# The order of the attention's steps: both output steps of a half side by side

**Profiler page.** The page is one execution under the profiler, slowest core; times in us unless marked ns, Lnnn a source line. Parts: engine busy times, 40 slices in busy tenths (PEclk is TensorE's granted clock), DMA queues, the critical chain, the costliest instruction groups (busy, mean ns, idle before and its releaser), DMA issues.

```text
span 458.9 us, 9830 instructions
## 1 busy us (share of the span) xinstructions
PE 429.2 (94%) x3738; PEld 379.4 (83%) x3738; DVE 298.7 (65%) x540; ACT 262.2 (57%) x691; POOL 233.5 (51%) x176
## 2 busy tenths in 40 slices
...
GB/s 234 353 121 36 35 50 67 36 70 54 77 0 14 116 3 24 90 14 109 10 2 1 59 25 4 51 53 1 31 60 62 89 113 120 106 97 121 87 52 46
...
## 3 DMA queue, kind: packets, MB, share of 16 engines
...
q10 hardware_dynamic: 256, 0.39, 0.3%
...
## 4 chain that ended last, share of the span: by engine, by line
PE 82%; DVE 10%; ACT 3%; issue 2%; DMA 2%; SPq 0%; DVEq 0%; ACTq 0%
PE bank L1014 52%; PE bank L1156 8%; PE bank L1213 7%; PE bank L1174 7%; PE bank L1186 3%; DMA lora_raw<-in_lora_pairs 2%; PE bank L1033 1%; PE bank L1140 1%; PE bank L1203 1%; DVE q_t L762 1%; DVE res L746 1%; PE bank L1044 1%; DVE rot L728 1%; DVE small L698 0%; PE bank L1115 0%
## 5 line engine op out<-in xcount | busy, mean ns | idle before, releaser
L1014 PE MATMUL bank<-hi_t,w_hi 128*128 128x512 f32 x240 | 97.9, 408 | 3.3 <-DVE lo_t L839 1.4
L1014 PE MATMUL bank<-lo_t,w_hi 128*128 128x512 f32 x240 | 94.8, 395 | 0.0
L1014 PE MATMUL bank<-hi_t,w_lo 128*128 128x512 f32 x240 | 94.6, 394 | 0.0
L480 POOL TENSOR_TENSOR w_lo<-w_raw,w_hi 128x640 fp32r<-128x640 f32 x28 | 44.0, 1572 | 68.3 <-ACT w_hi L642 68.3
L1014 PEld LDWEIGHTS bank<-hi_t,w_hi 128*128 128x128 f32 x240 | 45.8, 191 | 13.0 <-issue 5.2
L586 ACT ACTIVATE probs<-probs,neg_max 128x128 f32<-128x128 f32 x128 | 49.7, 393 | 11.6 <-DVE neg_max L925 11.5
L1014 PEld LDWEIGHTS bank<-hi_t,w_lo 128*128 128x128 f32 x240 | 45.5, 190 | 10.8
L1014 PEld LDWEIGHTS bank<-lo_t,w_hi 128*128 128x128 f32 x240 | 45.9, 191 | 7.2
L423 POOL TENSOR_TENSOR w_lo<-w_raw,w_hi 128x512 fp32r<-128x512 f32 x24 | 31.0, 1296 | 26.5 <-ACT w_hi L523 26.4
L485 POOL TENSOR_TENSOR wo_lo<-wo_raw,wo_hi 128x256 fp32r<-128x256 f32 x28 | 30.7, 1098 | 26.6 <-ACT wo_hi L649 26.6
L600 ACT ACTIVATE probs<-probs,row_inv 128x128 f32<-128x128 f32 x128 | 40.5, 391 | 5.6 <-DVE row_inv L932 5.2
...
## 6 DMA issues: line engine op xcount, KB each, us to landing
...
```

Of the source, the lines that this page charges most:

```text
L480: pool.tensor_tensor(out=w_lo[:, 0, n % 2, 0:UPW], in0=raw_up(n), in1=w_hi[:, 0, n % 2, 0:UPW].bitcast(f32), op=ALU.subtract).then_inc(up_ ...
L1014: last = pe.matmul(dst, lhs(a, at), rhs(b, at), start=n == 1, stop=n == 3 * len(contraction), **more)
```

**Timings so far.**

- time, median of 3 (range): 460.47 us (459.85 to 461.49)
- the profiled execution's own time: 460.7 us, span 458.9 us
- TensorE matmuls busy: 429.2 us (94%)
- VectorE, ScalarE, GpSimd busy: 298.7, 262.2, 233.5 us
- share of the chain that ended last on TensorE: 82%
- TensorE busy from 50 to 304 us: 253.7 of 254 us
- TensorE busy from 304 to 324 us: 15.8 of 20 us

**Task.**

```python
h = _layernorm(x) * (1 + ca) + sa
x = x + ga * attn(h)          # RMS norm, LoRA projections, RoPE, 64-wide causal window, output projection
h = _layernorm(x) * (1 + cb) + sb
x = x + gb * moe(h)           # 8 experts of 176, top 2, and a shared one of 352
# in attn:
scores = jnp.einsum('bhqd,bhkd->bhqk', Q, K) / math.sqrt(DH)
attn = jax.nn.softmax(scores + mask[None, None], axis=-1)
out = jnp.einsum('bhqk,bhkd->bhqd', attn, V)
```

**Patch.** The lists of all engines are in another order; no step is added or taken away, and the code of the steps is the same. In TensorE's list the two output steps of a half stand next to each other 16 times (1 time before), mostly with a score step behind them; before, the score step mostly stood between the two. The lists of the other engines follow, and the end of the attention is ordered anew.

```diff
 PE_ORDER = schedule("""
-    Q0.0 Q1.0 G0.1 G1.1 V0.0 V1.0 Q2.0 Q3.0 Q4.0 Q5.0 Q6.0 Q7.0 Q0.1 G2.1 S0.0 Q1.1 Q2.1
-    S1.0 V2.0 V3.0 P0.0 T0.0 V0.1 Q3.1 V1.1 T1.0 Q4.1 Q5.1 O0.0 Q6.1 P0.1 O1.0 S0.1 G0.2
-    W0.0 G1.2 Q7.1 V2.1 T2.0 Q0.2 W1.0 G2.2 T3.0 Q1.2 O2.0 S1.1 O3.0 G0.3 V3.1 Q2.2 Q3.2
...
-    V2.6 V3.6 O0.6 S0.7 O1.6 P0.7 Q5.7 Q6.7 W0.6 Q7.7 T3.6 W1.6 V0.7 O2.6 T0.7 O3.6 S1.7
-    V1.7 T1.7 W2.6 O0.7 W3.6 O1.7 V2.7 T2.7 V3.7 W0.7 T3.7 W1.7 O2.7 O3.7 W2.7 Z0.8 Z1.8
+    Q0.0 Q1.0 G0.1 G1.1 V0.0 V1.0 Q2.0 Q3.0 Q4.0 Q5.0 Q6.0 G2.1 S0.0 V2.0 Q7.0 Q0.1 Q1.1
+    V3.0 T0.0 P0.0 S1.0 Q2.1 Q3.1 T1.0 V0.1 G0.2 O0.0 O1.0 S0.1 P0.1 Q4.1 V1.1 W0.0 G1.2
+    Q5.1 Q6.1 W1.0 G2.2 V2.1 T2.0 Q7.1 V3.1 T3.0 Q0.2 O2.0 O3.0 S1.1 G0.3 T0.1 V0.2 T1.1
...
+    W3.5 O0.6 O1.6 S0.7 T2.6 Q6.7 W0.6 T3.6 V3.6 Q7.7 W1.6 P0.7 T0.7 O2.6 O3.6 S1.7 T1.7
+    V0.7 W2.6 V1.7 W3.6 O0.7 O1.7 T2.7 V2.7 W0.7 T3.7 W1.7 V3.7 O2.7 O3.7 Z0.8 W2.7 Z1.8
     W3.7 FU0.8 LG0.8 Z2.8 FU1.8 FU2.8 Z3.8 FD0.8 LG1.8 GG0.8 FD1.8 FU3.8 FD2.8 FU4.8 FU5.8 GG1.8 FD3.8
...
 ACT_ORDER = schedule("""
...
-    E3.7 O2.7 O3.7 X0.7 X1.7 T2.7 V2.7 V3.7 DH0.8 DH1.8 T3.7 X2.7 X3.7 ZR0.8 ZK0.8 ZK1.8 ZH0.8
+    V1.7 E3.7 DH0.8 O3.7 X0.7 X1.7 T2.7 DH1.8 V2.7 T3.7 V3.7 ZR0.8 X2.7 X3.7 ZK0.8 ZH0.8 ZK1.8
...
 DVE_ORDER = schedule("""
...
-    W1.7 ZV0.8 XL2.7 XL3.7 ZN0.8 W2.7 ZL0.8 ZL1.8 W3.7 ZV1.8 ZN1.8 LG0.8 FM0.8 ZL2.8 FL0.8 GA0.8 GA1.8
+    W1.7 ZV0.8 ZN0.8 XL2.7 XL3.7 ZL0.8 W2.7 ZL1.8 W3.7 ZV1.8 ZN1.8 LG0.8 FM0.8 ZL2.8 FL0.8 GA0.8 GA1.8
...
 POOL_ORDER = schedule("""
-    QB0.0 GL0.1 GL1.1 QB1.0 QB2.0 QB3.0 GL2.1 QB0.1 PG0.0 GT0.2 QB1.1 PL0.0 QB2.1 PG0.1 PL0.1 GL0.2 GL1.2
+    QB0.0 GL0.1 GL1.1 QB1.0 QB2.0 GL2.1 QB3.0 QB0.1 GT0.2 PG0.0 QB1.1 PL0.0 PG0.1 GL0.2 PL0.1 GL1.2 QB2.1
...
```

More of the change, by code:

```diff
@@ L51 @@
 PE_ORDER = schedule("""
-    Q0.0 Q1.0 G0.1 G1.1 V0.0 V1.0 Q2.0 Q3.0 Q4.0 Q5.0 Q6.0 Q7.0 Q0.1 G2.1 S0.0 Q1.1 Q2.1
-    S1.0 V2.0 V3.0 P0.0 T0.0 V0.1 Q3.1 V1.1 T1.0 Q4.1 Q5.1 O0.0 Q6.1 P0.1 O1.0 S0.1 G0.2
-    W0.0 G1.2 Q7.1 V2.1 T2.0 Q0.2 W1.0 G2.2 T3.0 Q1.2 O2.0 S1.1 O3.0 G0.3 V3.1 Q2.2 Q3.2
-    T0.1 Q4.2 W2.0 Q5.2 T1.1 V0.2 P0.2 W3.0 G1.3 Q6.2 T2.1 Q7.2 G2.3 O0.1 S0.2 O1.1 Q0.3
-    Q1.3 W0.1 Q2.3 T3.1 V1.2 Q3.3 O2.1 S1.2 O3.1 V2.2 T0.2 Q4.3 T1.2 V3.2 W1.1 G0.4 Q5.3
-    V0.3 W2.1 G1.4 P0.3 O0.2 S0.3 O1.2 Q6.3 W3.1 V1.3 T2.2 Q7.3 W0.2 G2.4 Q0.4 T3.2 Q1.4
@@ L58 @@
[L58 to L63, removed]
@@ L64 @@
-    V2.6 V3.6 O0.6 S0.7 O1.6 P0.7 Q5.7 Q6.7 W0.6 Q7.7 T3.6 W1.6 V0.7 O2.6 T0.7 O3.6 S1.7
-    V1.7 T1.7 W2.6 O0.7 W3.6 O1.7 V2.7 T2.7 V3.7 W0.7 T3.7 W1.7 O2.7 O3.7 W2.7 Z0.8 Z1.8
+    Q0.0 Q1.0 G0.1 G1.1 V0.0 V1.0 Q2.0 Q3.0 Q4.0 Q5.0 Q6.0 G2.1 S0.0 V2.0 Q7.0 Q0.1 Q1.1
+    V3.0 T0.0 P0.0 S1.0 Q2.1 Q3.1 T1.0 V0.1 G0.2 O0.0 O1.0 S0.1 P0.1 Q4.1 V1.1 W0.0 G1.2
+    Q5.1 Q6.1 W1.0 G2.2 V2.1 T2.0 Q7.1 V3.1 T3.0 Q0.2 O2.0 O3.0 S1.1 G0.3 T0.1 V0.2 T1.1
+    Q1.2 G1.3 O0.1 O1.1 Q2.2 V1.2 T2.1 Q3.2 P0.2 W2.0 Q4.2 G2.3 W3.0 T3.1 V2.2 Q5.2 G0.4
@@ new lines @@
+    O2.1 O3.1 S0.2 Q6.2 W0.1 Q7.2 Q0.3 W1.1 V3.2 Q1.3 P0.3 W2.1 Q2.3 Q3.3 T0.2 Q4.3 T1.2
+    Q5.3 W3.1 G1.4 Q6.3 O0.2 O1.2 S1.2 V0.3 Q7.3 W0.2 Q0.4 S0.3 G2.4 Q1.4 T2.2 Q2.4 Q3.4
+    T3.2 W1.2 G0.5 O2.2 O3.2 S1.3 G1.5 V1.3 T0.3 Q4.4 W2.2 P0.4 V2.3 V3.3 Q5.4 G2.5 W3.2
+    Q6.4 T1.3 Q7.4 O0.3 O1.3 S0.4 G0.6 V0.4 T2.3 Q0.5 W0.3 G1.6 Q1.5 T3.3 Q2.5 W1.3 Q3.5
+    T0.4 O2.3 O3.3 S1.4 Q4.5 W2.3 T1.4 V1.4 P0.5 W3.3 Q5.5 T2.4 G2.6 O0.4 O1.4 S0.5 V2.4
+    W0.4 Q6.5 Q7.5 T3.4 W1.4 Q0.6 Q1.6 T0.5 V3.4 V0.5 Q2.6 V1.5 O2.4 O3.4 S1.5 Q3.6 Q4.6
@@ L66 @@
+    T1.5 V2.5 G0.7 W2.4 Q5.6 O0.5 O1.5 V3.5 Q6.6 Q7.6 T2.5 V0.6 G1.7 W3.4 T3.5 V1.6 G2.7
+    S0.6 W0.5 V2.6 Q0.7 Q1.7 T0.6 Q2.7 P0.6 W1.5 O2.5 O3.5 S1.6 Q3.7 W2.5 T1.6 Q4.7 Q5.7
+    W3.5 O0.6 O1.6 S0.7 T2.6 Q6.7 W0.6 T3.6 V3.6 Q7.7 W1.6 P0.7 T0.7 O2.6 O3.6 S1.7 T1.7
+    V0.7 W2.6 V1.7 W3.6 O0.7 O1.7 T2.7 V2.7 W0.7 T3.7 W1.7 V3.7 O2.7 O3.7 Z0.8 W2.7 Z1.8
     W3.7 FU0.8 LG0.8 Z2.8 FU1.8 FU2.8 Z3.8 FD0.8 LG1.8 GG0.8 FD1.8 FU3.8 FD2.8 FU4.8 FU5.8 GG1.8 FD3.8
-    FD4.8 FU6.8 FD5.8 FU7.8 FU8.8 FD6.8 FU9.8 FD7.8 FU10.8 FD8.8 FU11.8 FD9.8 FU12.8 FD10.8 FU13.8 FD11.8 FU14.8
+    FU6.8 FD4.8 FU7.8 FD5.8 FU8.8 FD6.8 FU9.8 FD7.8 FU10.8 FD8.8 FU11.8 FD9.8 FU12.8 FD10.8 FU13.8 FD11.8 FU14.8
@@ L72 @@
 ACT_ORDER = schedule("""
[L73 to L83, removed]
-    E3.7 O2.7 O3.7 X0.7 X1.7 T2.7 V2.7 V3.7 DH0.8 DH1.8 T3.7 X2.7 X3.7 ZR0.8 ZK0.8 ZK1.8 ZH0.8
+    GH0.1 GH1.1 V0.0 V1.0 GH2.1 V2.0 E0.0 E1.0 O0.0 O1.0 V3.0 T0.0 GR0.2 E2.0 T1.0 PH0.0 V0.1
@@ new lines @@
+    E3.0 O2.0 O3.0 X0.0 X1.0 GH0.2 PH0.1 V1.1 GH1.2 GR0.3 GH2.2 V2.1 T2.0 E0.1 V3.1 T3.0 O0.1
+    E1.1 X2.0 X3.0 O1.1 T0.1 GH0.3 V0.2 T1.1 E2.1 E3.1 O2.1 O3.1 GH1.3 V1.2 T2.1 GR0.4 X0.1
+    T3.1 X1.1 PH0.2 V2.2 GH2.3 E0.2 E1.2 O0.2 O1.2 X2.1 X3.1 GH0.4 V3.2 T0.2 T1.2 PH0.3 GH1.4
+    X0.2 X1.2 V0.3 E2.2 E3.2 O2.2 O3.2 GR0.5 GH2.4 T2.2 E0.3 T3.2 E1.3 O0.3 X2.2 X3.2 O1.3
+    GH0.5 GH1.5 V1.3 T0.3 E2.3 O2.3 V2.3 V3.3 GR0.6 PH0.4 GH2.5 T1.3 E3.3 X0.3 O3.3 X1.3 V0.4
+    T2.3 GH0.6 E0.4 O0.4 T3.3 GH1.6 E1.4 O1.4 X2.3 X3.3 T0.4 E2.4 T1.4 V1.4 O2.4 E3.4 PH0.5
@@ L85 @@
+    GR0.7 O3.4 T2.4 X0.4 X1.4 V2.4 E0.5 O0.5 T3.4 E1.5 O1.5 V3.4 GH2.6 V0.5 V1.5 X2.4 X3.4
+    T0.5 E2.5 T1.5 V2.5 E3.5 O2.5 O3.5 GH0.7 V3.5 T2.5 V0.6 GH1.7 X0.5 T3.5 X1.5 V1.6 GH2.7
+    E0.6 V2.6 O0.6 E1.6 O1.6 GR0.8 X2.5 X3.5 T0.6 PH0.6 E2.6 T1.6 E3.6 O2.6 O3.6 X0.6 X1.6
+    T2.6 E0.7 T3.6 V3.6 O0.7 E1.7 UH0.8 O1.7 UH1.8 X2.6 X3.6 T0.7 PH0.7 T1.7 E2.7 V0.7 O2.7
+    V1.7 E3.7 DH0.8 O3.7 X0.7 X1.7 T2.7 DH1.8 V2.7 T3.7 V3.7 ZR0.8 X2.7 X3.7 ZK0.8 ZH0.8 ZK1.8
     ZH1.8 ZR1.8 SI0.8 UH2.8 ZK2.8 ZH2.8 HI0.8 GX0.8 SI1.8 UH3.8 SI2.8 ZK3.8 ZH3.8 HI1.8 UH4.8 GI0.8 DH2.8
@@ L86 @@
     GK0.8 GX1.8 HI2.8 DH3.8 SI3.8 UH5.8 DH4.8 GI1.8 HI3.8 SI4.8 UH6.8 HI4.8 SI5.8 GK1.8 UH7.8 DH5.8 HI5.8
-    DH6.8 SI6.8 UH8.8 DH7.8 HI6.8 SI7.8 UH9.8 HI7.8 SI8.8 UH10.8 DH8.8 HI8.8 SI9.8 UH11.8 DH9.8 HI9.8 SI10.8
+    SI6.8 UH8.8 DH6.8 HI6.8 SI7.8 UH9.8 DH7.8 HI7.8 SI8.8 UH10.8 DH8.8 HI8.8 SI9.8 UH11.8 DH9.8 HI9.8 SI10.8
     UH12.8 DH10.8 HI10.8 SI11.8 UH13.8 DH11.8 HI11.8 SI12.8 UH14.8 DH12.8 HI12.8 SI13.8 UH15.8 DH13.8 HI13.8 SI14.8 UH16.8
@@ L95 @@
 DVE_ORDER = schedule("""
[L96 to L106, removed]
@@ L107 @@
-    M3.6 N2.6 W1.5 XL2.5 XL3.5 QA2.7 QA3.7 N3.6 W2.5 QA4.7 W3.5 M0.7 P0.7 XL0.6 XL1.6 QA5.7 N0.7
-    QA6.7 W0.6 QA7.7 M1.7 W1.6 N1.7 XL2.6 XL3.6 M2.7 M3.7 W2.6 N2.7 N3.7 W3.6 XL0.7 XL1.7 W0.7
-    W1.7 ZV0.8 XL2.7 XL3.7 ZN0.8 W2.7 ZL0.8 ZL1.8 W3.7 ZV1.8 ZN1.8 LG0.8 FM0.8 ZL2.8 FL0.8 GA0.8 GA1.8
+    QA0.0 QA1.0 G0.1 G1.1 R0.0 QA2.0 QA3.0 QA4.0 QA5.0 QA6.0 G2.1 M0.0 M1.0 QA7.0 N0.0 QA0.1 N1.0
+    QA1.1 R1.0 P0.0 R2.0 M2.0 QA2.1 QA3.1 M3.0 N2.0 G0.2 R3.0 N3.0 R4.0 P0.1 XL0.0 XL1.0 QA4.1
+    W0.0 G1.2 QA5.1 QA6.1 W1.0 G2.2 M0.1 QA7.1 N0.1 M1.1 QA0.2 N1.1 XL2.0 XL3.0 G0.3 M2.1 M3.1
@@ new lines @@
+    QA1.2 N2.1 G1.3 N3.1 QA2.2 QA3.2 P0.2 W2.0 QA4.2 G2.3 W3.0 XL0.1 XL1.1 QA5.2 G0.4 M0.2 M1.2
+    QA6.2 N0.2 W0.1 N1.2 QA7.2 QA0.3 W1.1 XL2.1 XL3.1 QA1.3 P0.3 W2.1 QA2.3 QA3.3 QA4.3 QA5.3 W3.1
+    G1.4 QA6.3 XL0.2 XL1.2 M2.2 M3.2 QA7.3 N2.2 W0.2 N3.2 QA0.4 G2.4 QA1.4 M0.3 QA2.4 M1.3 N0.3
+    W1.2 QA3.4 N1.3 G0.5 XL2.2 XL3.2 G1.5 M2.3 QA4.4 W2.2 N2.3 P0.4 QA5.4 G2.5 W3.2 QA6.4 M3.3
+    QA7.4 N3.3 XL0.3 XL1.3 G0.6 M0.4 QA0.5 W0.3 N0.4 G1.6 QA1.5 M1.4 QA2.5 W1.3 N1.4 QA3.5 XL2.3
+    XL3.3 M2.4 QA4.5 W2.3 M3.4 N2.4 P0.5 W3.3 QA5.5 N3.4 G2.6 XL0.4 XL1.4 M0.5 W0.4 N0.5 QA6.5
@@ L110 @@
+    QA7.5 M1.5 W1.4 QA0.6 N1.5 QA1.6 QA2.6 XL2.4 XL3.4 M2.5 QA3.6 QA4.6 M3.5 N2.5 G0.7 W2.4 N3.5
+    QA5.6 QA6.6 QA7.6 G1.7 W3.4 XL0.5 XL1.5 G2.7 M0.6 M1.6 W0.5 N0.6 QA0.7 QA1.7 N1.6 QA2.7 P0.6
+    W1.5 XL2.5 XL3.5 M2.6 QA3.7 W2.5 M3.6 N2.6 QA4.7 QA5.7 N3.6 W3.5 XL0.6 XL1.6 M0.7 QA6.7 W0.6
+    M1.7 N0.7 QA7.7 W1.6 N1.7 P0.7 XL2.6 XL3.6 M2.7 M3.7 N2.7 W2.6 W3.6 N3.7 XL0.7 XL1.7 W0.7
+    W1.7 ZV0.8 ZN0.8 XL2.7 XL3.7 ZL0.8 W2.7 ZL1.8 W3.7 ZV1.8 ZN1.8 LG0.8 FM0.8 ZL2.8 FL0.8 GA0.8 GA1.8
     FM1.8 GA2.8 ZL3.8 GC0.8 FL1.8 LG1.8 FM2.8 GA3.8 FL2.8 GA4.8 GA5.8 FM3.8 GC1.8 FL3.8 FM4.8 FL4.8 FM5.8
```

12 lines of the change are left out of this document (6 added, 6 removed).

**Predicted.** TensorE, without real idle time from about 50 to 304 us, was taken to bound the attention; 460.5 + 2.0 - 1.5 + 0.3 = 461.3 us, range 458.4 to 463.4.

**After the run.** New time over old: 1.0049, so close to no change.

The changed kernel is slower: 462.26 us, median of 8 runs (461.18 to 464.38), against 460.18 us (459.05 to 461.49, 8 runs) for the kernel before. The ratio is 1.0049, with a 95% interval from 1.0028 to 1.0069, which is 2.3 us of 460.2.

The account below looks back on a forecast made before the run.

Parts of the forecast that it names:

- the end of the attention: After the last outputs, the reordered steps start the norm's chain and first FFN step earlier: estimated 1.5 us of wait regained.
- the drain: In 15 new side-by-side pairs of output steps, the second waits until the first has finished, 0.13 us each: +2.0 us.
- scores behind the pair save no switch: Score steps in the attention take 1.91 us with an output step or other work behind them, so no visible saving.
- the early score steps: At the first score step, now ahead of two other steps, rotated inputs may not be ready: +0.3 us estimated.

**Why the prediction was right: slower, by two losses and one gain.**

The forecast was 461.3 us from 460.5 (+0.8 us), between 458.4 and 463.4; the measured time is 462.26 us from 460.18, a ratio of 1.0049 (1.0028 to 1.0069), or +2.3 us. The direction and the range held, but the range reached over both signs, so lying in it says little, and +0.8 us by itself would have been a change within 0.3%. The size came out low because one term of the sum was far too small: the price of steps that come before VectorE and GpSimd can feed them.

**The main cause.** Two losses of about the same size, 1.9 us each, outweigh a gain of 1.4 us at the end of the attention. The first is the drain: with both output steps of a half side by side, the second waits until the first has drained, 0.13 us each time. The kernel before with this alone (12 score steps moved behind their pair in TensorE's list) took 463.31 us against 460.78, a ratio of 1.0052 (1.0033 to 1.0071); the 12 drains are 1.5 us of these 2.4, and about 1 us are two delays that only that run shows, where the other engines' lists were left as they were. The prediction had read the price from the one pair that already stood together, 1.39 us from start to start against 1.26 us for a step by itself, and multiplied it by 15 new pairs: +2.0 us. In the trace after, the 16 pairs cost 2.0 us where one cost 0.13 before, so 1.9 us more. This term was right. The code asks for the wait: both steps add into the same two banks, from different halves of the rows. The Trainium skill, "TensorEngine Tiling (Array Packing)", section "Restrictions and Gotchas", says that different row tiles cannot access the same PSUM bank at once and that software has to synchronize them; the trace shows the price of this wait, 0.13 us, and no run here leaves the wait out, so that it is needed is not shown.

**No gain from fewer neighbours of another shape.** The prediction said that scores behind the pair save no switch, since a score step took 1.91 us with an output step or other work behind it. In the trace after, the undisturbed score steps take 1.91 us too, and the output step in front of one takes 1.25 us, as before. By the Trainium skill, "TensorEngine Tiling (Array Packing)", section "Tiling Modes", "Changing tiling mode (not just tile) drains the TensorE", so one would expect fewer switches to save time. The trace shows no such saving: output and score steps use tiles of different shape (64x128 and 64x64), and the score step and the output step in front of it kept their lengths in the new order. A saving between the two output steps, which now have no other shape between them, could only lie inside the 1.38 us; the 0.13 us is what is left after it.

**The second loss, and the term that failed: the early score steps.** The prediction gave +0.3 us, a guess with no row behind it, to the risk that the first score step, S0.0, came before its inputs were ready. S0.0 did not wait. S0.1, the first score step of the next pair of heads, moved from 73.92 to 68.12 us and idled 1.27 us for GpSimd; behind that the clock was granted at its lower level for a while (0.67 on average from 66.80 to 71.60 us), and the step took 3.40 us in place of 1.91. The cause is the load on the helpers: from 60.00 to 66.80 us VectorE was busy for 6.73 of 6.80 us, and its residual product and sum (1.70 and 1.72 us) lay over the GpSimd sum that S0.1 needs, which took 2.25 us instead of 1.27. Moving S0.1 alone behind the next values step gave 463.26 us, a ratio of 1.0057 (1.0043 to 1.0072), no gain: that values step then idled the same 1.27 us, because VectorE had not emptied its bank. Moving VectorE's two residual steps to an idle stretch gave 460.98 us against 460.80 for the kernel before, ratio 1.0008 (0.9994 to 1.0022): the sum took 1.26 us, the wait fell to 0.29 us, and 0.41%, or 1.9 us, of the loss went. So a term of +0.3 us measured about 1.9 (0.7 to 3). The forecast looked for a late input at S0.0 alone, and not at whether VectorE and GpSimd had room to deliver earlier for the steps behind it.

**The end of the attention** was forecast at -1.5 us. The kernel before with that part alone took 459.21 us against 460.80, ratio 0.997 (0.9955 to 0.9985): -1.4 us. The size was right, and the norm's chain did start earlier, with the first expert step. But the forecast counted the gain on the wait of 2.01 us before W2.7 (the output projection behind the last outputs), and that wait gave only 0.92 us. The larger part came at the first expert step, whose wait was 1.83 us with the old end at full clock and 0.26 with the new, and 0.89 us was lost again, as the last outputs now wait for the values step moved in front of them. The time came out near the forecast partly because these parts balance. What each of the moves gave was not run by itself.

**The sum.** The new drains are +1.9 us in the trace after, the early stall is +1.9 us and the end -1.4 us by the runs: together +2.4, against +2.3 measured for the whole. The stall is itself the difference that moving the two residual steps made, so the test that does not lean on it is the kernel with them moved: drains and end alone give 1.9 - 1.4 = +0.5 us, and it measured +0.4 (-0.3 to +1.0). The terms from runs have intervals of about 0.7 to 1.2 us to either side, so the division between drains and stall is no finer than that. Of the stall, 1.0 us is idle time. How much of the rest is the lower clock behind the stall stays open: the profiled execution of the change had it over S0.1 and lost 1.5 us to it, while the one with S0.1 moved had an equal wait and kept the full clock there, and still its ratio was 1.0057.

**What to carry to other kernels.**

Two steps that add into the same accumulators from different parts of the array are best kept apart by other work; here a score step of 1.91 us between them hid the wait, and put side by side they paid 0.13 us in each of 16 places. Before a step is moved ahead, the engines that feed it have to be read in that stretch: where they are full, the wait comes back at the next step that asks them, as it did here, and moving their own deferrable work away took most of it. And moving steps in one engine's list only, with the lists of the others left as they were, is no clean experiment: 11 score steps put back between the output steps in TensorE's list cost about 10 us (472.44 us in place of 462.26), and 12 moved the other way about 1 us beside their drains.

**What the runs showed that had not been expected.**

GpSimd's sum of 128x512 float32 took 2.25 us while VectorE ran products or sums with both inputs in SBUF, and 1.26 us once these were moved away. In these rows the one that starts second is the one that is stretched. At 65.25 us VectorE's product of 128x1024 began under a GpSimd difference of 128x512 that ran from 64.59 us, and took 1.70 us; the next GpSimd sum, from 65.82 us, began under that product and took 2.25. Some microseconds earlier in the trace of the changed kernel VectorE was first, and only GpSimd paid (VectorE's row, then GpSimd's):

```profile
56.20 1.22 DVE L815 TENSOR_TENSOR res<-res,mod_b 128x1024 f32<-128x1024 f32 x1
```

```profile
56.43 2.13 POOL L447 TENSOR_TENSOR q_t<-rot 128x512 f32<-128x512 f32 x1 [0.54 <-DVE rot L728]
```

The Trainium skill, "SBUF — State Buffer", section "SBUF: two separate sides", states that a VectorE instruction with two SBUF inputs and a GpSimd instruction that reads SBUF lock out each other, and that the first to start keeps the port; these rows agree. The kernel before had such overlaps too: a GpSimd difference of 128x512 from 67.21 us took 2.16 us under VectorE's residual sum, but S0.1 came only at 73.92 us and nothing waited.

TensorE's lower clock did not lie in the same place in each execution. In the kernel before it came at the end of the attention, in the run with the pairs alone, which has the same end, only behind it; each time TensorE had idled shortly before. The two stretches, from 304 to 313 and from 313 to 322 us, with the pairs alone, and then from 304 to 312 and from 312 to 319.3 us in the kernel before (columns as above):

```profile
304.00:313.00 9.00, 8.51 (x86) 8.03 (x86) 4.21 (x10) 3.60 (x8) 2.20 (x3) 1.00 0.24 67
313.00:322.00 9.00, 4.55 (x39) 4.04 (x35) 5.40 (x16) 5.36 (x8) 0.00 (x0) 1.00 0.00 1
```

```profile
304.00:312.00 8.00, 5.52 (x59) 4.90 (x58) 4.62 (x13) 3.17 (x7) 2.20 (x3) 1.00 0.26 76
312.00:319.30 7.30, 5.60 (x32) 5.10 (x32) 3.64 (x9) 3.54 (x6) 0.00 (x0) 0.77 0.00 1
```

The clock is 1.00 in one and 0.77 in the other behind the same wait of 2.01 us. One score step lost 1.49 us to the lower clock in one execution (3.40 us in place of 1.91), so a comparison of two single traces can be off by more than a microsecond, and the medians are needed beside them.
